# Waiting for the high and the low part of split operands at the pass that reads each

**Profile.** One profiled execution on the slowest core, in us unless ns is written; L12 is line 12 of the kernel. 1 busy time (PEld: TensorE's weight loads), 2 busy tenths in 40 slices (PEclk: granted clock), 3 DMA queues, 4 the chain that ended last, 5 costly groups with the idle time before them and its releaser, 6 DMA issues. The chain is left out here.

```text
span 2105.6 us, 37359 instructions
## 1 busy us (share of the span) xinstructions
PE 1980.8 (94%) x13954; PEld 1304.3 (62%) x13968; DVE 1034.3 (49%) x1999; ACT 745.3 (35%) x1559; POOL 740.0 (35%) x722
## 2 busy tenths in 40 slices
PE   7979999998999999999999959999999959999998
PEld 3458888884666666666666525665666645666665
DVE  4555555533555554555555623343343435555554
ACT  3521111222555555555555621011111143444441
POOL 0000000110566665565665510011010146766762
PEclk9989999999999999999999979999999979999999
DMA  5433333323222223322223352231231555665661
GB/s 178 136 121 92 108 104 104 120 91 77 63 66 63 65 65 92 84 65 62 65 64 93 81 165 66 61 91 57 78 86 49 151 180 168 197 208 188 199 207 44
DMA packets 313217, 223.86 MB, mean 106 GB/s; under 512 B 247984, under 2 KB 284848, under 8 KB 308896
## 3 DMA queue, kind: packets, MB, share of 16 engines
q1 hardware_dynamic: 282560, 211.49, 34.6%
q10 hardware_dynamic: 30560, 11.02, 2.0%
HBM read 170.76 MB, written 51.65 MB: 106 GB/s over the span
## 5 line engine op out<-in xcount | busy, mean ns | idle before, releaser
L826 POOL TENSOR_TENSOR b_probT<-b_exp,b_probT 128x448 f16<-128x448 f32 (+2 forms) x256 | 266.1, 1042 | 297.2 <-ACT b_probT L889 297.2
L441 POOL TENSOR_TENSOR cT<-ctx_raw,cT 128x375 f16<-128x375 f32 x256 | 224.3, 896 | 140.1 <-ACT cT L436 140.1
L665 PE MATMUL a_pr<-a_yT,proj_q_p 128*128 128x256 f16 x2016 | 223.2, 273 | 0.0
L665 PEld LDWEIGHTS a_pr<-a_yT,proj_q_p 128*128 128x128 f16 x2016 | 197.3, 98 | 23.4
L1025 PE MATMUL b_kv_ps<-wkv_p,cT 128*128 128x384 f16 (+1 forms) x1152 | 210.8, 325 | 0.0
L1021 PE MATMUL b_kv_ps<-cT,wkv_p 128*128 128x375 f16 x1152 | 200.4, 325 | 3.7 <-PEq L458 3.7
L956 DVE TENSOR_REDUCE b_nmax<-b_mx_ps 112x2 f16<-112x974 f32 x128 | 149.6, 1169 | 107.0 <-PE b_mx_ps L1037 107.0
L1062 PE MATMUL b_s_ps<-b_qT,b_kT 96*128 96x448 f16 (+5 forms) x768 | 190.5, 356 | 2.2 <-DMA b_qT<-b_nrow 2.2
L1077 PE MATMUL b_o_ps<-b_probT,b_v 128*128 128x448 f16 (+5 forms) x768 | 187.3, 351 | 3.8 <-POOL b_probT L826 3.8
L887 ACT ACTIVATE b_exp<-b_s_ps 128x448 f32<-128x448 f32 (+2 forms) x256 | 137.6, 538 | 122.0 <-PE b_s_ps L1062 114.4
L1475 PE MATMUL c_t_ps<-c_y2T,Mt 128*128 128x128 f16 x2688 | 154.3, 220 | 17.1 <-issue 15.9
(11 more groups left out here) (204 smaller groups left out, 2883.0 us busy)
## 6 DMA issues: line engine op xcount, KB each, us to landing
ctx_raw<-in_ctx_t SPq DMA_DIRECT2D x32, 1500.0 KB, 7.8
d_cn_raw<-in_ctx_nat SPq DMA_DIRECT2D x30, 512.0 KB
b_qT<-qk_scratch SPq DMA_DIRECT2D x32, 336.0 KB, 4.4
o_scratch<-b_o SPq DMA_DIRECT2D x128, 84.0 KB, 1.9
qk_scratch<-a_heads SPq DMA_DIRECT2D x70, 144.0 KB, 2.1
x_scratch<-c_x SPq DMA_DIRECT2D x14, 512.5 KB, 3.2
raw<-in_x SPq DMA_DIRECT2D x14, 512.0 KB, 3.6
c_x<-in_x SPq DMA_DIRECT2D x14, 512.0 KB, 3.3
```

The source lines that it names most:

```text
L441: pool.tensor_tensor(cT[:, p, 1, k, 0:S], ctx_raw[:, k, :], cT[:, p, 0, k, 0:S], ALU.subtract).then_inc(split_lo, 1)
L665: last = mm(pr[:, n % PR, 0:GT * P], w[:, b, k, at * P:(at + 1) * P], yT[:, g % 2, a, k, :], start=(x == 0 and k == 0), stop=(x == 2 and k ...
L826: pool.tensor_tensor(pT[0:m, c, 1, :], ex[0:m, i % 2, :], pT[0:m, c, 0, :], ALU.subtract).then_inc(p_lo, 1)
```

**Timings so far.**

| what | value |
|---|---|
| time of the profiled execution, span | 2107.38 us, 2105.6 us |
| TensorE matmuls (PE) busy | 1980.8 us, 94% of the span |
| VectorE, ScalarE, GpSimd busy | 1034.3, 745.3, 740.0 us |
| mean granted TensorE clock | 0.979 |
| idle of PE in front of L1475, folded projection (14 tiles) | 15.9 us in 13 gaps, put down to "issue" |
| idle of PE in front of L1808, gating product (16 batches) | 17.3 us, put down to "issue" |
| idle of PE in front of L1817, probabilities turned (16 batches) | 4.8 us in 1 gap, released by the GpSimd subtraction L1585 |

**Computes.**

```python
x = x + tanh(g_xattn[0]) * L0_xattn(layernorm(x), ctx, ...)
x = x + tanh(g_ffn[0]) * L0_ffn(layernorm(x), ...)
# second attention: the two projections are folded, Q K^T = (y Wq^T + bq)(c Wk^T + bk)^T
attn = softmax((Q @ K.T) * scale);  x = x + tanh(g_xattn[1]) * (attn @ ctx)
# second feed-forward, y = layernorm(x)
out = y @ W.T + b
probs = softmax(y @ gate_w.T + gate_b)          # 4 ranks, the best one is taken
x = x + tanh(g_ffn[1]) * (out + routed(y @ A[:r].T @ B[:, :r].T))
```

**Change tried.** Three waits of TensorE are moved; nothing is computed otherwise, and no instruction of another engine changes. The wait for the low part of the rows (`y2T_lo`, `y3T_lo`) stands in front of the third pass in place of the first. In front of the six transposes of the probabilities, one wait for the low part becomes a wait for the high part before the first three and one for the low part before the last three.

```diff
                             pe.wait_ge(y2T_hi, s)
-                            pe.wait_ge(y2T_lo, s)
                             for h in range(2):
                                 wait(pe, t32_ready, 2 * (s - 2) + h + 1)
                                 for m in range(h * KD // 2, (h + 1) * KD // 2):
                                     for n, (a, b) in enumerate(PASSES):
+                                        if m == 0 and n == 2:
+                                            pe.wait_ge(y2T_lo, s)
                                         for k in range(KD):
                                             last = mm(t_ps[:, h, m * P - h * HALF:(m + 1) * P - h * HALF],
...
                         pe.wait_ge(y3T_hi, s)
-                        pe.wait_ge(y3T_lo, s)
                         wait(pe, low_lo, s - 1)
...
                         for n, (a, b) in enumerate(PASSES):
+                            if n == 2:
+                                pe.wait_ge(y3T_lo, s)
                             for k in range(KD):
                                 last = mm(ag_ps[0:Q, 0:AG], y3T[:, a, k, :], wag_p[:, b, k, :],
...
-                        pe.wait_ge(p_lo, s + 1)
                         for part in range(2):
+                            pe.wait_ge((p_hi, p_lo)[part], s + 1)
                             for c, (a, n) in enumerate(CH):
```

**After the run.** Faster: a run takes 1.3% less time than it did.

The changed kernel took 2077.93 us (median of four runs, 2077.36 to 2080.97) against 2103.8 us before: a ratio of 0.9872 with a 95% interval of 0.986 to 0.9884, 25.9 us less. The forecast was 2079 us in a range of 2073 to 2089.

The account below looks back on a forecast made before the run. The prediction took TensorE, busy for 94% of the span, to bound both stages. Stage C's 12.7 us and stage D's 12 us summed to 24.7 us off 2103.86, so 2079 us, with a range of 2073 to 2089.

Parts of the forecast that it names:

- the gaps called "issue" were the wait for the low part: TensorE's gaps before the changed lines, 1.12 us in stage C and 0.90 in D, end as the low part's subtraction ends.
- Stage C, 0.91 us in each of 14 tiles, 12.7 us: Stage C: 16 matmuls of 0.057 us run ahead and fill 0.91 of the 1.12 us gap; 12.7 us over 14 tiles.
- All of it should count: Stage C: TensorE has no other wait there near its limit, so the whole 12.7 us should be saved.
- Stage D, 0.75 us in each of 16 batches, 12 us: Stage D: 16 matmuls, 0.93 us, cover the 0.90 us gap; 0.75 us counted for each of 16 batches, 12 us.
- the room that the forecast had counted: Stage D: gate's result done at 1892.17, read at 1892.71 us: room of 0.5 us, plus about 0.3 from VectorE's earlier chain.
- VectorE's chain moves along by about 0.3 us: Stage D: the gate's chain on VectorE begins earlier too, adding about 0.3 us to the gate's room of 0.5 us.
- the strongest rival: VectorE's fixed chain makes stage D give everything back, broken pipelining eats stage C's share: about 2106 us; no separate chance given.
- the two single waits for the probabilities keep the gain: Stage D: with 0.8 us of room and three transposes running ahead, hardly anything is lost at the probabilities.
- waits in the middle of the stream might break its pipelining: Part of the strongest rival: waits in the matmul stream break its pipelining and eat stage C's share; no separate chance given.

**Why the prediction was right.**

The main cause: TensorE, which sets the pace in both stages, stood idle while VectorE made the low part of the rows, though the first two of three passes don't read that part. Idle time before the two products fell from 34.4 to 7.0 us, and the kernel from 2103.8 to 2077.93 us. Two runs show that this is the cause and not something that goes with it. With 8 matmuls ahead of the low part in place of 16 (and one wait for the probabilities, as before) the kernel saved 14.0 us, about half. And with no wait moved, but the rows turned earlier, so that the low part comes sooner, it took 2078.89 us, the same as with the change.

**That the gaps called "issue" were the wait for the low part** was right. It was read from the end of the subtraction, 0.10 us before the matmuls began in either stage. After the change what is left of the gaps bears VectorE's and ScalarE's names. ScalarE's are two exceptions: of the 2.42 us in the last tile of stage C 1.1 us were a wait for the high part, which no moved wait for the low part can fill, and of the last batch's 2.18 us in stage D 1.0 us.

**Stage C, 0.91 us in each of 14 tiles, 12.7 us.** Right for 13 tiles: ten ordinary tiles took 313.94 us in place of 323.18, 0.92 us less each, which makes 12.0 us for 13. "All of it should count" was wrong for the last tile: from the start of its subtraction to the first scores of stage D 23.79 us passed before and after, because GpSimd's queue isn't done sooner, and the idle time before those scores grew by 1.8 us (9.6 to 11.4). With the last tile put back as it was, that gap fell to 9.4 us and the kernel took 2078.45 us, as with the change. With stage C's wait alone moved it took 2091.77 us, 13.8 us less; from its first to its last folded matmul the stage shrank by 12.4 us in the changed kernel.

**Stage D, 0.75 us in each of 16 batches, 12 us.** Right: from the first to the last attention product, 15 batches apart, the stage shrank by 11.4 us, 0.76 us a batch. With the gating product's wait alone moved the kernel took 2092.12 us, 13.5 us less, of which this stretch accounts for 11.6. The mean hides two sizes. Before, the starts of the gating product lay 22.52 us apart; now they lie 21.67 us apart in three ordinary slots and 21.88 us in ten, 0.85 and 0.64 us less. In those ten the attention product follows the gate's transposes about 0.2 us later. The weight loads of these transposes wait for the gate's low part in 15 of 16 batches, 4.6 us in all and none before, so the room that the forecast had counted was used up.

**That VectorE's chain moves along by about 0.3 us** was right. The gate's first step no longer stands in VectorE's order waiting for the gating product (0.59 us before), so the chain from the end of the rows' low part to the gate's result took 1870.99 - 1865.05 = 5.94 us, against 1892.17 - 1885.86 = 6.31 us before: 0.37 us less. It kept part of stage D's gain, but the strongest rival (a fixed chain, all of stage D given back, about 2106 us) overstated what was at stake. TensorE came to the gate's transposes 6.85 us behind the low part before (1892.71) and 6.01 us after (1871.06). With a chain of 6.31 us it could still have come at about 6.4 us, so by an estimate from these rows about 0.5 of the 0.84 us would have stayed.

**That the two single waits for the probabilities keep the gain** was a wrong reason for a right number. Their low part was done at 1868.73 us, and TensorE came at 1869.02: it needed no running ahead. The forecast had moved the gate's chain alone, but the probabilities' moved as well: their low part was done 3.68 us behind the rows' low part, against 4.04 us before. Without the split the kernel took 2079.55 us, and with the split alone 2105.36 us; neither can be told from its counterpart. It shortens one gap, in the first slot, from 4.8 to 4.3 us; whether it is worth up to 1 us more stays open.

**That waits in the middle of the stream might break its pipelining** was part of the strongest rival and didn't come. With the rows turned earlier as well, the idle time that VectorE's low part had left before the folded projection went from 2.4 us to none, with the waits still in mid-stream.

**What to carry to other kernels.**

When an operand comes in parts that different passes read, wait for each part where it is first read, and give the bottleneck engine the passes that need the early part first. What it is worth is the smaller of the gap and the work that can run ahead, times the repetitions, as far as the next waits have room; read that room from when the next operands are done and when they are read, and look at the last repetition by itself, where another engine's queue may end the stage. The same gap can also be closed by starting the operand's chain earlier, and both together gave the best kernel, 2071.68 us. The Trainium skill ("Perfetto Trace Analysis", Optimization Strategy) says to find the gaps on the saturated engine and make what they depend on start sooner or finish faster; the run with earlier turning agrees with it (2078.89 us), and the change adds the third way, to ask for it later.

**What the runs showed of the hardware that was not expected.**

After the handover between the stages, in which it stands idle, TensorE runs on a lower granted clock, and for how much of the first scores differs from trace to trace. Windows over the first 24 score matmuls of stage D (us, PE busy, PEld, DVE, ACT, POOL, granted clock, DMA share, GB/s), of the kernel before, of the kernel after and of the one with the last tile as before:

```profile
1720.00:1726.80 6.80, 6.71 (x24) 4.61 (x24) 0.13 (x2) 0.00 (x0) 0.00 (x0) 0.59 0.83 286
```

```profile
1705.80:1711.40 5.60, 5.58 (x24) 3.88 (x24) 0.08 (x1) 0.00 (x0) 0.00 (x0) 0.71 0.86 271
```

```profile
1704.00:1709.40 5.40, 5.36 (x24) 3.78 (x24) 0.07 (x1) 0.00 (x0) 0.00 (x0) 0.74 0.86 267
```

The clocks are means: in windows of 1 us it stands at 0.50 first, the level of 1.2 GHz, and at 1.00, that of 2.4 GHz, at the end. The idle time of the kernel before (9.65 us) lies between those of the other two (11.42 and 9.39 us), so a longer gap alone doesn't make these matmuls slower. Over all eleven traces 9.39 us of idle time went with 5.33 to 5.52 us for the 24 matmuls (three traces), 9.65 and 9.78 us with 6.71 and 6.63, and from 10.55 to 11.45 us of idle the time fell from 6.25 to 5.54 us. Why is not shown. Kernels whose last tile of stage C waits as before lie in both of the first two groups, so of the difference between the two profiles before and after about 1.1 us need not come from the change.

The stages ahead of the change aren't still either. The first folded projection began at 1281.2 us with the probabilities' waits alone and at 1287.1 us with the gating product's wait alone, two kernels that are the same up to there (and as the kernel before, 1284.1 us). So the two profiles before and after can differ by a few us that are not the change: they differ by 29.5 us of span, and the medians by 25.9. A gain of a few us is read from the length of the stage, and the time needs many runs.
